# Per-sequence scatter into fixed expert regions, and expert results added straight onto the output rows

## The chip, the cores and the metric

The kernel runs as one program on one core of a Trainium2 chip. The metric is the device time of that program in microseconds (us).

## The reference

A gated block over 8 sequences of 512 rows of 256 values (4096 rows in all) has two halves. The first adds to x an attention over a context of the same size, with 16 heads and a bias made of pairs of boxes; the change only alters the name of the tensor that it writes. The second half is a mixture of 8 experts:

```python
logits = silu(xn @ rw1 + rb1) @ rw2 + rb2          # xn = layernorm(x), 256 -> 1024 -> 8
k_logits, k_index = top_k(logits, 2)
k_prob = softmax(k_logits)
for e in range(8):
    we = sum(where(k_index == e, k_prob, 0.0))
    out = out + we * (silu(xn @ w1[e] + b1[e]) @ w2[e] + b2[e])   # 256 -> 1024 -> 256
x = x + tanh(g_ffn) * out
```

Each row needs two of the eight experts, so 8192 pairs of a row and an expert are computed.

## The kernel before

`program` runs six blocks one after another; each starts when every engine has ended the one before. `box_terms`, `project` and `attend` make the first half. `attend` writes its rows to the DRAM tensor `x1_dram`. The last three are those of the change.

`route` goes over the 8 sequences, four blocks of 128 rows at a time. SyncE (SP) loads the rows. VectorE (DVE) normalizes sequence b+1 (`normalize`, L1263: bn_stats, bn_aggr, a square root on ScalarE, a scaling into `xt`) while TensorE (PE) works on sequence b: eight groups of six matmuls (L1414, `ps_h` has two buffers, so group j waits for the Silu of group j-2), eight transposes of the next sequence's rows (L1404) and 64 narrow matmuls that give the 8 logits of each row (L1424). ScalarE (ACT) runs `deviation(b + 1)`, the square root, ahead of the eight Silus of sequence b (L1379), and loads a function table at each change of function. GpSimd (POOL) keeps the normalized rows of all sequences in `xn` (L1247). SP fills all of `xs_dram` with zeros meanwhile (L1230). After the last logits, one chain on DVE (L1311 to L1356) finds the two experts of every row, their weights, the counts per expert, the first slot of each expert (each is padded to whole tiles of 256 rows, so 2·4096/256 + 8 = 40 tiles are always computed) and each row's two slots. Then POOL issues 64 indirect DMAs (L1253), each of which scatters 128 rows to `xs_dram`.

`experts` goes over the tiles. Per tile SP reads the tile's expert number from SBUF into a register (`value_load`), loads 256 rows and w1 (1 MB, both on the semaphore `rows_in`), b1, w2 (1 MB) and b2. Every fp32 operand is split into a high part (ACT's casts L1549, L1551, L1565 and DVE's L1583) and a low part (DVE L1574, L1576, L1585; w2's on POOL, L1532), and each product is three matmuls. PE turns the rows of the next tile (L1609) between `front(t)` (48 matmuls, L1621) and `back(t - 1)` (48 matmuls, L1636). DVE adds b2 into `yt` (L1594) and POOL stores `yt` to `ys_dram` (L1537). Each engine runs `front(t)`, `back(t - 1)`, `front(t + 1)`, `back(t)`, and so on; SP runs `load_first(t)`, `load_second(t - 1)`. What SP waits for ahead of b2 is

```python
                after(y_ready, t.n - 1)
                sp.dma_start(b2_sb[t.i][:], b2[bass.ds(e, 1)].rearrange("o d -> (o d)").partition_broadcast(P)).then_inc(b2_in[t.i], 16)
```

so SP issues the rows and w1 of tile t+2 (`load_first`) behind the sum of tile t-2.

`combine` loads all 4096 rows, gathers the two results of each row with 64 indirect DMAs (L1664), four blocks deep, does two multiply-adds per block on DVE (L1672, L1675) and stores `out` in eight pieces (L1684).

## Time and profile before

| | us |
|---|---|
| median of 3 runs (lowest, highest) | 2826.31 (2816.91, 2827.03) |
| the profiled execution, its own time | 2824.12 |
| its span, first to last instruction | 2822.5 |
| `route`, first instruction to the first one of `experts` | 1898.2 to 2225.1 |
| `experts`, to the first one of `combine` | 2225.1 to 2726.4 |
| `combine` | 2726.4 to 2822.5 |
| mean granted TensorE clock over the span | 0.908 |

Positions are microseconds from the span's start. The page gives PE as busy 83% of the span, DVE 56%, ACT 46% and POOL 25%; these are means over stages with different limits, so what a stage is worth has to be read from its own window.

### The profile page before, as it was taken

What the parts mean: (1) busy time and instruction counts of PE and PEld (TensorE: products, weight loads), DVE (VectorE), ACT (ScalarE), POOL (GpSimd) and SP (SyncE); (2) the same over time, 40 slices, a digit from 0 to 9 for tenths busy, and PEclk for the clock granted to TensorE, in tenths of its full rate; (3) what the DMA queues carried; (4) which work ended last, traced back from release to release, by engine and by line L of the source; (5) the groups of instructions that cost most, each with busy time, mean ns of one, the idle gap of its engine ahead of it and who ended that gap; (6) DMA issues with size and microseconds to landing.
All of it is one profiled execution on the core that took longest, in us unless ns stands there. A gap on an engine that the chain in (4) does not pass through costs nothing. (4 is left out here: it accounts for less than half of the span.)

```text
span 2822.5 us, 53415 instructions
## 1 busy us (share of the span) xinstructions
PE 2352.0 (83%) x19220; PEld 1771.9 (63%) x19220; DVE 1588.7 (56%) x2619; ACT 1311.3 (46%) x1510; POOL 696.8 (25%) x713
## 2 busy tenths in 40 slices
PE   3599999679999999999999999958990299999950
PEld 2366666456666666666666666637880299999950
DVE  4577777557665666666566666622112166666633
ACT  2333333266555565656555565503330166666620
POOL 0122222222121111212121121000005344444446
PEclk8799999889999999999999999987775599999975
DMA  4334333356555545555555555516002467777744
GB/s 107 123 128 163 128 127 140 135 141 162 142 144 134 131 126 139 151 139 143 134 127 127 138 151 146 115 42 202 0 0 73 154 216 235 234 235 235 235 154 150
DMA packets 390956, 402.91 MB, mean 143 GB/s; under 512 B 76349, under 2 KB 350141, under 8 KB 390717
## 3 DMA queue, kind: packets, MB, share of 16 engines
q1 hardware_dynamic: 381402, 372.86, 46.4%
q0 software_dynamic: 9344, 27.27, 2.7%
q8 instruction: 129, 2.11, 0.3%
q14 instruction: 81, 0.66, 0.1%
HBM read 236.23 MB, written 95.90 MB: 118 GB/s over the span
## 5 line engine op out<-in xcount | busy, mean ns | idle before, releaser
L889 ACT ACTIVATE att_prob<-att_ps_s 128x1024 f32<-128x1024 f32 x256 | 258.8, 1023 | 450.6 <-PE att_ps_s L1075 448.7
L977 DVE SCALAR_TENSOR_TENSOR att_prob<-att_ps_g,att_prob 128x512 f32<-128x512 f32 x512 | 329.7, 686 | 232.4 <-PE att_ps_g L1095 231.6
L432 DVE TENSOR_REDUCE prj_top<-prj_ps_s 128x2 f32<-128x1024 f32 x256 | 296.0, 1216 | 103.0 <-PE prj_ps_s L550 103.0
L846 POOL TENSOR_TENSOR att_dist<-att_cm,centre 128x256 f32<-128x256 f32 x128 | 76.6, 618 | 995.2 <-DVE att_turn L964 960.0
L1109 PE MATMUL att_ps_v<-att_prob,att_v 128*64 128x256 f32 x2048 | 286.1, 401 | 1.1 <-DVE att_acc L986 0.7
L1095 PEld LDWEIGHTS att_ps_g<-att_wide,att_raw 64*128 64x128 f32 x4096 | 276.3, 192 | 15.5
L1095 PE MATMUL att_ps_g<-att_wide,att_raw 64*128 64x128 f32 x4096 | 277.3, 276 | 0.0
L1075 PE MATMUL att_ps_s<-att_q,att_k 64*128 64x256 f32 x2048 | 264.3, 377 | 0.0
L1532 POOL TENSOR_TENSOR ex_w_lo<-ex_w,ex_w_hi 128x2048 fp32r<-128x2048 f32 x40 | 184.5, 4612 | 265.6 <-ACT ex_w_hi L1565 265.6
L1559 ACT ACTIVATE ex_hid<-ex_ps_h,ex_b 128x256 f32<-128x256 f32 x320 | 151.9, 475 | 154.4 <-PE ex_ps_h L1621 147.2
L1075 PEld LDWEIGHTS att_ps_s<-att_q,att_k 64*128 64x128 f32 x2048 | 195.7, 188 | 24.6
L1091 PE MATMUL att_ps_g<-att_ys,att_zs 64*128 64x512 f32 x512 | 141.6, 549 | 61.3 <-DMA att_raw<-att_feat 43.3
L1621 PE MATMUL ex_ps_h<-ex_x_hi,ex_w_hi 128*128 128x256 f32 x640 | 181.9, 284 | 8.7 <-DVE ex_w_lo L1574 5.0
L1636 PE MATMUL ex_ps_y<-ex_w_hi,ex_hid_hi 128*128 128x256 f32 x640 | 182.9, 286 | 1.6 <-issue 1.6
L1621 PE MATMUL ex_ps_h<-ex_x_hi,ex_w_lo 128*128 128x256 f32 x640 | 180.9, 283 | 0.0
L1621 PE MATMUL ex_ps_h<-ex_x_lo,ex_w_hi 128*128 128x256 f32 x640 | 180.7, 282 | 0.0
L1636 PE MATMUL ex_ps_y<-ex_w_lo,ex_hid_hi 128*128 128x256 f32 x640 | 179.7, 281 | 0.0
L1636 PE MATMUL ex_ps_y<-ex_w_hi,ex_hid_lo 128*128 128x256 f32 x640 | 179.7, 281 | 0.0
L1109 PEld LDWEIGHTS att_ps_v<-att_prob,att_v 128*64 128x64 f32 x2048 | 127.1, 139 | 73.8 <-issue 6.3
L1114 PE MATMUL att_ps_x<-att_prob,att_ones 128*32 128x256 f32 x2048 | 166.6, 398 | 0.0
L1574 DVE TENSOR_TENSOR ex_w_lo<-ex_w,ex_w_hi 128x2048 fp32r<-128x2048 f32 x40 | 91.4, 2284 | 99.0 <-ACT ex_w_hi L1549 99.0
L1071 PE MATMUL att_ps_s<-att_negm,att_pick 64*128 64x512 f32 x512 | 129.1, 501 | 17.7 <-ACT att_prob L889 16.7
(238 smaller groups left out, 4887.5 us busy)
## 6 DMA issues: line engine op xcount, KB each, us to landing
ex_w<-in_w SPq DMA_DIRECT2D x80, 1024.0 KB, 6.0
att_raw<-att_feat SPq DMA_DIRECT2D x512, 128.0 KB, 3.4
att_k<-k_rows SPq DMA_DIRECT2D x64, 512.0 KB, 5.6
att_v<-v_rows SPq DMA_DIRECT2D x64, 512.0 KB, 4.2
q_rows<-prj_q_full SPq DMA_DIRECT2D x32, 512.0 KB, 2.7
k_rows<-prj_k_full SPq DMA_DIRECT2D x32, 512.0 KB, 3.5
...
```

Of the source, the lines that this page charges most:

```text
L432: nc.vector.tensor_reduce(top[:, t, 2 * s.j:2 * s.j + 2], ps_s[t % 2][:], op=ALU.max, axis=AX).then_inc(max_done, 1)
L889: nc.scalar.activation(out, ps_s[q % 2][:].rearrange("p e (a s) -> p e a s", a=2), ACT.Exp).then_inc(exp_done, 1)
L977: nc.vector.scalar_tensor_tensor(out=p, in0=ps_g[:, e, :].rearrange("p (h n) -> p h n", h=H), scalar=GEO_MIN, in1=p, op0=ALU.max, op1=ALU. ...
L1075: last = nc.tensor.matmul(ps_s[q % 2][:, e, a * RQ:(a + 1) * RQ], k_sb[u.i][rows[e], 2 * q + a, :], q_sb[u.half][rows[e], 2 * q + a, :], s ...
L1091: nc.tensor.matmul(ps_g[:, e, :].rearrange("p (h n) -> p h n", h=H), zs[u.i][rows[e], :], ys[blk][rows[e], :, at:at + 32], start=True, sto ...
L1095: last = nc.tensor.matmul(ps_g[:, e, :].rearrange("p (h n) -> p h n", h=H)[:, :, 8 * g:8 * g + 8], raws[u.i][rows[e], 4 * (c % 2) + g, blk ...
L1109: last = nc.tensor.matmul(ps_v[64 * e:64 * e + 64, a, :], v_sb[u.i][:, DK * h:DK * h + DK], prob[u.i][:, h, :], start=True, stop=True)
L1114: last = nc.tensor.matmul(ps_x[32 * i:32 * i + 32, 0:RQ], ones[:], prob[u.i][:, 4 * q + i, :], start=True, stop=True)
L1532: nc.gpsimd.tensor_tensor(w2_p[t.i][1][:], w2_sb[t.i][:], w2_p[t.i][0][:].bitcast(F32), ALU.subtract).then_inc(w2_low, 1)
L1559: nc.scalar.activation(hid[:, j, :], ps_h[j % 4][:, 0:SLOT_TILE], ACT.Silu, bias=b1_sb[t.i][:, j:j + 1]).then_inc(h_ready, 1)
L1621: last = nc.tensor.matmul(ps_h[j % 4][:, 0:SLOT_TILE], w1_p[t.i][a][:, k, at], x_p[c][:, k, :], start=n == 0, stop=n == 3 * KD - 1)
L1636: last = nc.tensor.matmul(ps_y[t.i][:, tb, :], hid_p[t.i][a][:, j, tb * P:(tb + 1) * P], w2_p[t.i][c][:, j, :], start=n == 0, stop=n == 3 ...
```

## The change

Three things change. Each expert gets a region of 4096 + 256 rows of `xs_dram`, so a row's slot is its region's start plus the number of earlier rows with that expert. That is known once the row's own sequence is routed: `choose`, `ranks` and `place` run per sequence, and POOL scatters sequence b-1 while PE works on sequence b. The zero fill becomes one padding tile behind each region's last row and one spare tile. Every scattered row carries its weight and its row number as two more values (`ROW` = 258), padding rows carry weight 0 and the row number 4096. Only up to 39 tiles are computed; `tile_row` says where each begins. And `attend` writes its rows to `out`; `experts` multiplies a tile's results by their weights and adds them onto `out` with two indirect DMAs, which leave out rows whose number is beyond 4095. `combine`, `ys_dram` and `x1_dram` are gone.

```diff
-N_TILES = 2 * TOK // SLOT_TILE + E
-SLOTS = N_TILES * SLOT_TILE
+N_TILES = (2 * TOK + E * (SLOT_TILE - 1)) // SLOT_TILE
+REGION = TOK + SLOT_TILE
+SPARE = E * REGION
+SLOTS = SPARE + SLOT_TILE
+ROW = D + 2
 SEP = 9
...
-            sp.wait_ge(zeroed, 1)
-            for i in range(SLOTS // (8 * P)):
-                sp.dma_start(xs_dram[i * 8 * P:(i + 1) * 8 * P, :].rearrange("(t p) d -> p t d", p=P), zeros[:]).then_inc(zero_stored, 16)
-            sp.wait_ge(zero_stored, 16 * (SLOTS // (8 * P)))
+            sp.wait_ge(pad_done, 3)
+            sp.dma_start(xs_dram[SPARE:SPARE + SLOT_TILE, :].rearrange("(t p) d -> p t d", p=P), pad[:]).then_inc(pad_stored, 16)
+            sp.wait_ge(ends_ready, 1)
+            for e in range(E):
+                end = sp.value_load(end_i[0:1, e:e + 1], min_val=REGION * e, max_val=REGION * e + TOK)
+                sp.dma_start(xs_dram[bass.ds(end, SLOT_TILE), :].rearrange("(t p) d -> p t d", p=P), pad[:]).then_inc(pad_stored, 16)
+            sp.wait_ge(pad_stored, 16 * (E + 1))
         @block.gpsimd
         def _(pool):
...
+            def keep(b, i):
                 pool.wait_ge(normed, b * NB + NB)
+                wait(pool, scattered, (b - 1) * (32 * NB))
                 pool.sem_inc(relay, 1)
-                nc.gpsimd.tensor_copy(xn[:, bass.ds(b * NB, NB), :], xt[:]).then_inc(kept, 1)
-            pool.wait_ge(kept, B)
-            pool.wait_ge(slots_ready, 1)
-            pool.wait_ge(zero_stored, 16 * (SLOTS // (8 * P)))
-            for t in range(NT):
                 for c in range(2):
-                    nc.gpsimd.indirect_dma_start(xs_dram, bass.IndirectOffsetOnAxis(slot[:, c, t:t + 1], 0), xn[:, t, :], None
-                                                 ).then_inc(scattered, 16)
+                    nc.gpsimd.tensor_copy(rows[c][i][:, :, 0:D], xt[:]).then_inc(kept, 1)
+                    nc.gpsimd.tensor_copy(rows[c][i][:, :, D + 1].bitcast(I32), token[:, bass.ds(b * NB, NB)]).then_inc(kept, 1)
+            def scatter(b, i):
+                pool.wait_ge(slots_ready, b * 2 + 2)
+                pool.sem_inc(relay, 1)
+                for t in range(NB):
+                    for c in range(2):
+                        nc.gpsimd.indirect_dma_start(xs_dram, bass.IndirectOffsetOnAxis(slot[i][:, c, t:t + 1], 0), rows[c][i][:, t, :], None
+                                                     ).then_inc(scattered, 16)
+            def sequence(b, i):
+                if not is_first(b):
+                    scatter(b - 1, 1 - i)
+                if not is_last(b):
+                    keep(b + 1, 1 - i)
+            keep(0, 0)
+            every_sequence(pool, sequence)
+            scatter(B - 1, 1)
             pool.wait_ge(scattered, 32 * NT)
...
+            def choose(b):
+                done = [b * CHOSEN]
+                def link(ins):
+                    done[0] = done[0] + 1
+                    ins.then_inc(chosen, 1)
+                    dve.wait_ge(chosen, done[0])
+                    dve.sem_inc(relay, 1)
+                dve.wait_ge(l_done, b + 1)
+                nc.vector.tensor_tensor(lg[:], ps_l[:], rb2_sb[:].unsqueeze(1).to_broadcast([P, NB, E]), ALU.add).then_inc(l_ready, 1)
+                dve.wait_ge(l_ready, b + 1)
+                dve.sem_inc(relay, 1)
+                for t in range(NB):
+                    last = nc.vector.max(top[:, t, :], lg[:, t, :])
+                link(last)
+                nc.vector.tensor_tensor(gap[:], top[:, :, 1], top[:, :, 0], ALU.subtract).then_inc(gap_ready, 1)
+                for t in range(NB):
+                    last = nc.vector.max_index(top_i[:, t, :], top[:, t, :], lg[:, t, :])
+                link(last)
+                link(nc.vector.tensor_copy(top_f[:], top_i[:, :, 0:2]))
+                for c in range(2):
+                    last = nc.vector.tensor_tensor(one_hot[c][:], top_f[:, :, c:c + 1].to_broadcast([P, NB, E]),
+                                                   iota_f[:].unsqueeze(1).to_broadcast([P, NB, E]), ALU.is_equal)
+                link(last)
+                nc.vector.tensor_tensor(both[:], one_hot[0][:], one_hot[1][:], ALU.add).then_inc(to_count, 1)
+                dve.wait_ge(to_count, b * 2 + 1)
+                dve.sem_inc(relay, 1)
+                at = upto[:, bass.ds(b * NB, NB + 1), :]
+                for t in range(NB):
+                    link(nc.vector.tensor_tensor(at[:, t + 1, :], at[:, t, :], both[:, t, :], ALU.add))
+                dve.sem_inc(to_count, 1)
...
+            def place(b, i):
+                done = [b * PLACED]
+                def link(ins):
+                    done[0] = done[0] + 1
+                    ins.then_inc(placed, 1)
+                    dve.wait_ge(placed, done[0])
+                    dve.sem_inc(relay, 1)
+                dve.wait_ge(counted, b + 1)
+                dve.wait_ge(kept, b * 4 + 4)
+                dve.sem_inc(relay, 1)
+                link(nc.vector.tensor_tensor(before[:], ps_c[:], base_f[:].unsqueeze(1).to_broadcast([P, NB, E]), ALU.add))
+                for c in range(2):
+                    last = nc.vector.tensor_tensor(one_hot[c][:], one_hot[c][:], before[:], ALU.mult)
+                link(last)
+                for c in range(2):
+                    last = nc.vector.tensor_reduce(slot_f[:, c, :], one_hot[c][:], op=ALU.add, axis=AX)
+                link(last)
+                nc.vector.tensor_copy(slot[i][:], slot_f[:]).then_inc(slots_ready, 1)
+                dve.wait_ge(gap_exp, b + 1)
+                dve.sem_inc(relay, 1)
+                link(nc.vector.tensor_scalar(den[:], gap[:], 1.0, None, ALU.add))
+                link(nc.vector.reciprocal(den[:], den[:]))
+                link(nc.vector.tensor_scalar(den[:], den[:], tg[:], None, ALU.mult))
+                nc.vector.tensor_copy(rows[0][i][:, :, D], den[:])
+                link(nc.vector.tensor_tensor(rows[1][i][:, :, D], den[:], gap[:], ALU.mult))
+                dve.sem_inc(slots_ready, 1)
...
+            def sequence(b, i):
+                if not is_first(b):
+                    choose(b - 1)
+                if not is_last(b):
                     normalize(b + 1)
+                if not is_first(b):
+                    place(b - 1, 1 - i)
+                if not is_last(b):
                     low_rows(b + 1)
-                dve.wait_ge(l_done, b + 1)
...
+            def exponential(b):
+                act.wait_ge(gap_ready, b + 1)
+                nc.scalar.activation(gap[:], gap[:], ACT.Exp).then_inc(gap_exp, 1)
+            def sequence(b, i):
+                for j in range(2):
+                    hidden(b, j)
+                if not is_first(b):
+                    exponential(b - 1)
+                if not is_last(b):
                     deviation(b + 1)
-                for j in range(NH):
-                    act.wait_ge(h_done, b * NH + (j + 1))
-                    if j == 0:
-                        wait(act, l_done, b)
-                    nc.scalar.activation(hid[:, j, :], ps_h[j % 2][:], ACT.Silu, bias=rb1_sb[:, j:j + 1]).then_inc(h_ready, 1)
-                if not last:
+                for j in range(2, NH):
+                    hidden(b, j)
+                if not is_last(b):
                     high_rows(b + 1)
...
+            def ranks(b):
+                pe.wait_ge(to_count, b * 2 + 2)
+                wait(pe, placed, b * PLACED)
+                pe.sem_inc(relay, 1)
+                flat = ps_c[:].rearrange("p t e -> p (t e)")
+                nc.tensor.matmul(flat, below[:], both[:].rearrange("p t e -> p (t e)"), start=True, stop=False)
+                last = nc.tensor.matmul(flat, ones[:], upto[:, bass.ds(b * NB, NB), :].rearrange("p t e -> p (t e)"), start=False, stop=True)
+                if is_last(b):
+                    last = nc.tensor.matmul(ps_n[:], ones[:], upto[:, NT, :], start=True, stop=True)
+                last.then_inc(counted, 1)
+            def sequence(b, i):
+                pe.wait_ge(xn_ready, b + 1)
+                for j in range(NH):
+                    hidden(b, j)
+                    if j == NH // 2 and not is_first(b):
+                        ranks(b - 1)
+                if not is_last(b):
+                    turn(b + 1)
+                logits(b)
...
+                row = sp.value_load(tile_row[0:1, bass.ds(t.n, 1)], min_val=0, max_val=SPARE)
                 after(turned, t.n - 1)
                 after(w1_low, t.n - 1)
-                sp.dma_start(xt[t.i][:], xs_dram[bass.ds(t.n * SLOT_TILE, SLOT_TILE), :].rearrange("(t p) d -> p t d", p=P)
+                sp.dma_start(xt[t.i][:], xs_dram[bass.ds(row, SLOT_TILE), 0:D].rearrange("(t p) d -> p t d", p=P)
                              ).then_inc(rows_in[t.i], 16)
...
-                after(y_ready, t.n - 1)
+                after(y_sum, t.n - 1)
                 sp.dma_start(b2_sb[t.i][:], b2[bass.ds(e, 1)].rearrange("o d -> (o d)").partition_broadcast(P)).then_inc(b2_in[t.i], 16)
+                row = sp.value_load(tile_row[0:1, bass.ds(t.n, 1)], min_val=0, max_val=SPARE)
+                after(added[t.i], t.use * (16 * TB))
+                sp.dma_start(tail[t.i][:], xs_dram[bass.ds(row, SLOT_TILE), D:ROW].rearrange("(t p) d -> p t d", p=P)
+                             ).then_inc(tail_in[t.i], 16)
...
             def store(t):
                 pool.wait_ge(y_ready, t.n + 1)
+                wait(pool, added[1 - t.i], t.before * (16 * TB))
                 pool.sem_inc(relay, 1)
-                pool.dma_start(ys_dram[bass.ds(t.n * SLOT_TILE, SLOT_TILE), :].rearrange("(t p) d -> p t d", p=P), yt[t.i][:]
-                               ).then_inc(stored[t.i], 16)
+                for tb in range(TB):
+                    pool.indirect_dma_start(out, bass.IndirectOffsetOnAxis(tail[t.i][:, tb, 1:2].bitcast(U32), 0), yt[t.i][:, tb, :], None,
+                                            bounds_check=TOK - 1, oob_is_err=False, compute_op=ALU.add).then_inc(added[t.i], 16)
             every_tile(pool, split, store)
             for i in range(2):
-                pool.wait_ge(stored[i], 16 * N_TILES // 2)
+                pool.wait_ge(added[i], 16 * TB * ((N_TILES + 1 - i) // 2))
...
-                wait(dve, stored[t.i], t.use * 16)
+                wait(dve, added[t.i], t.use * (16 * TB))
                 nc.vector.tensor_tensor(yt[t.i][:], ps_y[t.i][:], b2_sb[t.i][:].unsqueeze(1).to_broadcast([P, TB, D]), ALU.add
-                                        ).then_inc(y_ready, 1)
+                                        ).then_inc(y_sum, 1)
+                dve.wait_ge(tail_in[t.i], t.use * 16 + 16)
+                dve.wait_ge(y_sum, t.n + 1)
+                dve.sem_inc(relay, 1)
+                for tb in range(TB):
+                    last = nc.vector.tensor_scalar(yt[t.i][:, tb, :], yt[t.i][:, tb, :], tail[t.i][:, tb, 0:1], None, ALU.mult)
+                last.then_inc(y_ready, 1)
...
-def combine(nc, x1_dram, ys_dram, slot, weight, out):
...
-        slot = m.sb("slot", [P, 2, NT], U32)
-        weight = m.sb("weight", [P, 2, NT])
+                   centre, inv_size, out)
         tile_expert = m.sb("tile_expert", [1, N_TILES], I32)
-        route(nc, x1_dram, rw1, rb1, rw2, rb2, g_ffn, xs_dram, slot, weight, tile_expert)
-        experts(nc, xs_dram, ys_dram, w1, b1, w2, b2, tile_expert)
-        combine(nc, x1_dram, ys_dram, slot, weight, out)
+        tile_row = m.sb("tile_row", [1, N_TILES], I32)
+        route(nc, out, rw1, rb1, rw2, rb2, g_ffn, xs_dram, tile_expert, tile_row)
+        experts(nc, xs_dram, w1, b1, w2, b2, tile_expert, tile_row, out)
...
```

## Rows read from the trace of the kernel before

**Rows 1.** Stretches: length, busy of PE, PEld, DVE, ACT, POOL; clock, DMA share, GB/s.

```profile
1993.27:2018.82 25.55, 25.23 (x121) 22.06 (x121) 4.76 (x16) 9.27 (x12) 1.04 (x1) 0.77 0.00 0
...
2136.34:2225.10 88.76, 0.00 (x0) 0.00 (x0) 0.00 (x0) 0.00 (x0) 62.11 (x66) 0.50 0.27 95
...
2600.00:2700.00 100.00, 100.00 (x853) 100.00 (x852) 63.40 (x60) 67.70 (x92) 46.23 (x17) 1.00 0.73 229
```

**Rows 2.** Timeline, end of `route`: start, length; in brackets idle before and releaser.

```profile
2117.40 0.19 DVE L1291 TENSOR_TENSOR rt_lg<-rt_ps_l,rt_rb 128x32 f32<-128x32 f32 x1 [24.15 <-PE rt_ps_l L1424]
...
2136.34 1.19 POOL L1253 DMA_INDIRECT expert_in<-rt_xn,slot  x1 [62.58 <-DVE tile_expert L1356]
...
2216.17 0.96 POOL L1253 DMA_INDIRECT expert_in<-rt_xn,slot  x1 [0.30 <-issue]
...
2225.13 0.39 SPq L1511 DMA_DIRECT2D ex_xt<-expert_in  x1
```

**Rows 3.** Timeline of `experts` and `combine`: the last result and the last stores.

```profile
2718.72 0.69 DVE L1594 TENSOR_TENSOR ex_yt<-ex_ps_y,ex_b 128x512 f32<-128x512 f32 x1 [6.81 <-PE ex_ps_y L1636]
...
2748.43 71.09 SPq L1684 DMA_DIRECT2D out<-cb_x  x8
```

**Rows 4.** DMA issues of the page: count, KB each, median us to landing.

```profile
expert_out<-ex_yt POOLq DMA_DIRECT2D x40, 256.0 KB, 6.2
...
expert_in<-rt_xn,slot POOLq DMA_INDIRECT x64, 2.4
cb_row<-expert_out,slot POOLq DMA_INDIRECT x64, 2.8
```

**Rows 5.** Timeline of two tiles in the steady part of `experts`, by engine.

```profile
2611.55 0.60 PE L1609 MATMUL ex_ps_t<-ex_ident,ex_xt 128*128 128x128 f32 x4
...
2623.30 0.60 PE L1609 MATMUL ex_ps_t<-ex_ident,ex_xt 128*128 128x128 f32 x4
...
2620.97 1.05 POOL L1537 DMA_DIRECT2D expert_out<-ex_yt  x1
...
2618.01 0.69 DVE L1594 TENSOR_TENSOR ex_yt<-ex_ps_y,ex_b 128x512 f32<-128x512 f32 x1 [1.00 <-PE ex_ps_y L1636]
...
2618.93 0.34 SPq L1522 DMA_DIRECT2D ex_b<-in_b  x1
...
2620.83 0.37 SPq L1513 DMA_DIRECT2D ex_w<-in_w  x1
```

**Rows 6.** The w1 loads of `experts`, 2300 to 2700 us: issue in ns, then landing.

```profile
L1513 SPq DMA_DIRECT2D ex_w<-in_w x33: 372/373/373, 2303.6 to 2679.3; - x33
...
DMA to landing us min/median/max: 5.2/5.7/8.8
```

**Rows 7.** Timeline of one sequence in `route`: DVE, then ACT.

```profile
1993.27 0.19 DVE L1291 TENSOR_TENSOR rt_lg<-rt_ps_l,rt_rb 128x32 f32 x1 [9.57 <-PE rt_ps_l L1424]
1993.91 1.41 DVE L1268 BATCH_NORM_STATS2 rt_stats<-rt_xn 128x6 f32 x4 [0.46 <-issue]
1995.47 0.38 DVE L1272 BATCH_NORM_AGGREGATE rt_mv<-rt_stats 128x2 f32<-128x6 f32 x4 [0.15 <-DVE rt_stats L1268]
...
1995.89 0.30 ACT L1366 ACTIVATE rt_sd<-rt_mv,rt_eps 128x4 f32<-128x4 f32 x1 [12.15 <-DVE rt_mv L1272]
1996.20 1.28 ACT L1379 ACT_TABLE_LOAD   x1
1997.50 1.27 ACT L1379 ACTIVATE rt_hid<-rt_ps_h,rt_rb 128x512 f32<-128x512 f32 x2
1999.95 0.69 ACT L1379 ACTIVATE rt_hid<-rt_ps_h,rt_rb 128x512 f32<-128x512 f32 x1 [1.18 <-PE rt_ps_h L1414]
2001.35 0.69 ACT L1379 ACTIVATE rt_hid<-rt_ps_h,rt_rb 128x512 f32<-128x512 f32 x1 [0.71 <-PE rt_ps_h L1414]
```

**Rows 8.** Two short stretches at the start of `experts`, columns as in rows 1.

```profile
2245.00:2249.00 4.00, 1.22 (x11) 0.98 (x9) 2.99 (x4) 3.65 (x5) 0.00 (x0) 1.00 0.10 16
2249.00:2253.00 4.00, 1.81 (x8) 1.84 (x9) 2.09 (x2) 1.48 (x2) 2.55 (x1) 0.60 1.05 316
```

281 lines of the change are left out of this document (122 added, 159 removed).

## The prediction

> **What bounds the kernel now.** I read the view by stretch first, then the timelines around the borders of the last three blocks, then the landing times of the DMAs. The change leaves the first 1898 us alone. In `route`, PE is busy 25.23 of the 25.55 us of a sequence at a granted clock of 0.77, and DVE and ACT are not [rows 1]: the PE sets the pace there. From the last logits to the first load of `experts`, 107.7 us pass (2117.40 to 2225.13) in which PE has next to nothing: 18.9 us of the chain on DVE, then 64 scatters that POOL issues 1.267 us apart (2136.34 to 2216.17 are 63 steps), then 9.0 us until SP's first load [rows 2]. This stretch is bound by POOL's issue, as the DMA engines are busy 27% of it [rows 1]. In the steady part of `experts` PE is busy without a gap at the full clock [rows 1], 11.75 us a tile (two turns, 2611.55 and 2623.30) [rows 5]. Behind the last sum (2718.72 + 0.69 = 2719.4) comes `combine`, again 64 indirect DMAs and the stores, to the end of the span at 2822.5 [rows 3]. So two stretches of about 100 us each wait for POOL's issue with the PE idle; the change lays the first beside the matmuls of `route`, and turns the second into additions beside those of `experts`.
>
> **The end.** The last sum stands where it stood, moved by what comes before. Behind it: two multiplications by the weight, 0.9 us with their wait (a scaling of 128x256 in `route` starts 0.35 after the one before it, an estimate from the block's four; the row nearest here is the 0.69 of the sum itself, so 0.7 to 1.4), then two additions issued 1.27 apart, and the landing of the second. No addition by DMA is in the trace. A scatter lands in 2.4 us and a gather in 2.8 [rows 4]; an addition reads its row in HBM and writes it, so I bound it by the one and by the two one after the other: 2.4 to 5.2. A store that shared the engines with weight loads took 6.2 [rows 4]; that is a third, higher bound, although in the new order the next w1 load is issued only after the additions. I take the middle, 3.8. The span ends 0.9 + 1.3 + 3.8 = 6.0 us behind the last sum, at 2725.4 instead of 2822.5: **-97.1**.
>
> **One tile fewer.** 39 for 40: **-11.8** [rows 5]. How many tiles hold real rows doesn't matter; padding tiles are computed in full, now as before.
>
> **The end of `route`.** New path from the last logits: `choose` of the last sequence, `ranks`, `place`, eight scatters. `choose` has about ten dependent steps. A small operation takes 0.19, and its follower starts 0.15 later in one case and 0.46 in the other [rows 7]. With 0.15 it comes to 4.5 us (ten times 0.33, and 1.2 for the three maxima, three index searches and one comparison that stand beside the last of each kind); with 0.46 to 7.6. I take 4.5, as the 0.46 stood ahead of the first instruction of a block with a new address, which only the four running sums have. `ranks` 1.0, `place` up to the release 2.7 (seven steps at 0.33 and two paired operations), then seven steps of 1.267 are 8.9, and from the last scatter's start to SP's first load 9.0 as before [rows 2]: 26.1. SP's nine padding stores run beside the scatters, but begin only 0.7 behind `place`, and each of eight needs a register read and an issue: by SP's step from b2 to w1, 1.90 for a read and two issues [rows 5], about 1.3 each, so 10.4 + 2.4 for landing = 12.8 + 0.7 against 8.9 + 2.4; they end last by 2.2, so **28.3** instead of 107.7, **-79.4**. The zero fill that goes away cost nothing: it landed under the matmuls.
>
> **Within `route`.** POOL's work for a sequence (8 scatters, 10.1 us, 2.4 for landing, two copies of 1.04 and two small ones, some 15 us together) fits in a sequence of 25.5 where POOL had 1.04 [rows 1]; it starts behind `place`, some 16 us into a sequence, ends 1 to 2 us into the next, and `normalize` overwrites the rows that POOL copies only some 9 us into that, so 7 to 8 us are to spare. What does reach the PE is ACT. Before, the square root stood ahead of the first Silu; its end, and one table load of 1.28, held the first Silu until 1997.50, and the third ran at 1999.95 [rows 7]. Now the order is Silu, Silu, exponential, square root, Silu, with a table load ahead of each change. The second Silu ends at 1998.8 at the latest [rows 7]; then 1.28 + 0.23 + 1.28 + 0.30 + 1.28 = 4.4, so the third starts at 2003.3, 3.3 late. PE has two buffers and group 4 needs the third Silu's end: before, that end (2000.64) was 0.7 ahead of the end of group 3, just before 2001.35 [rows 7], so the PE loses 2.7. The square root's input isn't later than that: `choose` 4.5, 0.46 + 1.41 + 0.15 + 0.38 for the statistics, at 7 us after the logits, while ACT is ready for it at 2001.6, 8.3 after. `ranks` puts two small matmuls between groups: 0.5. The clock: a stretch in which the PE stood idle for some 5 us went from 1.00 to 0.60 [rows 8], while the new gap is about 3 us. If it falls, about a group and a half of 1.40 runs at half speed: 0 to 2.1, I take 1.1. The rule behind it (the Trainium skill, "TensorE: Matmul & The Clock Gate", Part 1: The HAM clock gate) is that an idle array drops to half its rate and has to be busy for a while to get back; in rows 8 the trace agrees. By that rule alone every gap would cost the 2.1, and the sum would be 6 us higher. Six sequences at 2.7 + 0.5 + 1.1 = 4.3: **+25.8**. The last sequence has no square root (one load less, 1.6 less work): **+1.7**. The start: the weights are issued behind the first rows, and a `Tanh` with its table joins: **+1**.
>
> **Within `experts`.** DVE has 0.9 more per tile of 11.75 us and POOL 1.5 more; they stand idle for 37% and 54% of this part [rows 1], so neither sets the pace. SP is: in `load_second(t)` it now waits until the additions of tile t-2 have landed, and behind this wait stands `load_first(t + 2)`, the rows and w1 for which the PE's turn waits, and after the turn, in order, everything else on PE. Step by step, for the tile whose sum is at 2618.01: POOL is free at 2620.97 [rows 5], second addition at 2622.3, landed 2626.1, SP's step to w1 1.90 [rows 5] and 0.4 for one more register read: w1 issued at 2628.4 (2620.83 before). It lands 5.7 later [rows 6]; the 256 pieces of 8 bytes of the tail ahead of it may cost an engine 16 times at most 47 ns (0.27 times 88.76 us [rows 1] over the 512 rows of 1 KB that each of 16 engines moved), 0 to 0.75, I take 0.5. Landed: 2634.6. Needed: the turn at 2623.30 + 11.75 = 2635.05. Room: 0.4 us, down from 8.5. From there each us late costs the PE 0.5 us a tile, since the ring (turn, split, additions, w1, turn) spans two tiles. With landings from 5.2 to 8.8 [rows 6] and so little room some tiles will stall: I put 0.15 for each of 35, **+5**; with landings of 2.4 it is 0. Three more reads at the start: **+1**.
>
> On the additions a rule of the skill bears (the Trainium skill, "Collectives: The Full Stack", The bandwidth ceiling: the fold count and why AG ≠ RS ≠ AR): a reduction by DMA reads two sources and so moves at about half the rate of a copy. No row here shows it; by it alone the landing would grow only by the transfer itself, to 2.8, and the +5 would be 0.
>
> **The sum.** -97.1 - 11.8 - 79.4 + 25.8 + 1.7 + 1 + 5 + 1 = -153.8. The span 2822.5 becomes 2668.7; with the 1.6 us around it (2824.12) **2670**. The profiled execution is 0.1% below the median 2826.31. What a measurement can tell from no change is about 0.5%, 14 us.
>
> **The rivals.**
> A. The additions land late (6.2, as the stores did, or 5.2): 1 to 2 us beyond the room, 0.5 to 1 us for each of 35 tiles, 18 to 35 instead of 5: 2683 to 2700. For it: 0.4 us of room after a chain of six estimates. Against: w1 doesn't share the engines with them any more. Chance 0.25.
> B. `choose` is slow (0.46 a step): 7.6, so the square root's input comes at 10.0 and not 8.3: 1.7 for six sequences and some 5 us at the end, +15: 2685. For it: one of the two gaps seen. Chance 0.12.
> C. Slower than before: the rows of an addition don't overlap; each of an engine's 8 waits for its own read and write, about 2 us of the 2.4 [rows 4], 16 us a landing. The loop would be 12 us too long, 6 us for each of 35 tiles, +210: 2880. It decides from a landing of 13 us, where 154 us are eaten. Against: gathers and scatters of the same rows overlap. Chance 0.04.
> D. POOL's scatters are not hidden in `route` (they wait for each other's landing, 8 times 2.4 on top), which uses up the 7 to 8 us to spare and adds up to 10 a sequence: 2730. Chance 0.03.
>
> **The numbers.** The forecast's own case has 0.56: from 2652 (no loss by clock -7, no stall -5, short landing and padding -6) to 2684 (clock +6, stalls and a longer `choose` +8). The range takes in A and B together, 2670 + 30 + 15 = 2715, and leaves out C and D and the tails: 2650 to 2715. Faster by over 0.5% are all cases but C: 0.95, with 0.01 for no change and 0.04 for slower.
>
> **What would show it.** The 64 scatters spread over `route` in eights with no stretch of them alone but the last; a sequence of 29 to 31 us; the third Silu of a sequence behind three table loads; 28 us from the last logits to `experts`; tiles 11.75 to 12.2 us apart with the PE's idle time, if any, ahead of L1609's successor; SP waiting for a DMA ahead of the tail load; the end some 6 us behind the last sum. It is wrong if additions land in over 4.5 us, if POOL takes much over 0.96 us to issue one, or if the PE waits in `route` for `to_count`.

## The result, and the profile after

Three runs of the changed kernel take 2746.97 us in the median (2741.50 to 2747.70); the kernel before takes 2826.31. The ratio is 0.971, with a 95% interval from 0.968 to 0.974. The change made the kernel faster, but by 79 us where 156 were forecast, and the range (2650 to 2715) doesn't hold the time.

The profiled execution of the changed kernel has a span of 2746.0 us (own time 2747.70). Cut at SP's first load of `route`, SP's first load of `experts`, and the start of the last sum on VectorE, the spans compare as follows, in us:

| Stretch | before | forecast | after | after less forecast |
|---|---|---|---|---|
| up to `route` | 1898.2 | 1898.2 | 1912.5 | +14.3 |
| `route`, to the first load of `experts` | 326.9 | 276.0 | 283.2 | +7.2 |
| `experts`, to the last sum | 493.6 (40 tiles) | 487.8 (39) | 538.9 (39) | +51.1 |
| last sum to the end | 103.8 | 6.7 | 11.4 | +4.7 |

So the two stretches in which GpSimd issued indirect DMAs alone are gone, nearly as forecast, and two thirds of what is missing lies in the tiles of `experts`. The views follow in that order.

**The route.** The busy time by stretch shows one sequence that answers to the first of [rows 1], from its second Silu to the next one's logits and running sums (the columns are the same).

```profile
2022.38:2050.72 28.34, 25.23 (x127) 21.73 (x126) 9.55 (x46) 11.15 (x15) 9.98 (x12) 0.82 0.10 37
```

GpSimd now has about 10 us of work in a sequence in place of 1.04, and TensorE 25.23 again. The timelines of the end, of GpSimd, VectorE and SP, answer to [rows 2]:

```profile
2164.91 0.19 DVE L1363 TENSOR_TENSOR rt_lg<-rt_ps_l,rt_rb 128x32 f32<-128x32 f32 x1 [14.21 <-PE rt_ps_l L1535]
...
2174.30 0.96 POOL L1303 DMA_INDIRECT expert_in<-rt_rows,rt_slot  x1 [12.78 <-DVEq L1413]
...
2175.17 10.03 SPq L1268 DMA_DIRECT2D expert_in<-rt_pad  x8
2195.68 0.41 SPq L1643 DMA_DIRECT2D ex_xt<-expert_in  x1
```

Only the eight scatters from 2174.30 on stand alone, and 30.8 us pass from the last logits to the first load of `experts`, for 107.7 before. Inside a sequence ScalarE changes its table three times, and TensorE stands idle for it. ScalarE's timeline of the fourth sequence answers to the ACT rows of [rows 7]; under it is TensorE's at the same place:

```profile
2022.38 0.69 ACT L1483 ACTIVATE rt_hid<-rt_ps_h,rt_rb 128x512 f32<-128x512 f32 x1 [1.68 <-PE rt_ps_h L1525]
2023.08 1.28 ACT L1487 ACT_TABLE_LOAD   x1
2024.38 0.21 ACT L1487 ACTIVATE rt_gap<-rt_gap 128x4 f32<-128x4 f32 x1
2024.60 1.28 ACT L1473 ACT_TABLE_LOAD   x1
2025.90 0.30 ACT L1473 ACTIVATE rt_sd<-rt_mv,rt_eps 128x4 f32<-128x4 f32 x1
2026.21 1.28 ACT L1483 ACT_TABLE_LOAD   x1
2027.51 1.26 ACT L1483 ACTIVATE rt_hid<-rt_ps_h,rt_rb 128x512 f32<-128x512 f32 x2
```

```profile
2024.74 0.40 PE L1525 MATMUL rt_ps_h<-rt_xn_hi,rt_rw_lo 128*128 128x512 f32 x1
2028.25 0.50 PE L1525 MATMUL rt_ps_h<-rt_xn_hi,rt_rw_hi 128*128 128x512 f32 x1 [3.10 <-ACT rt_hid L1483]
...
2029.23 0.63 PE L1525 MATMUL rt_ps_h<-rt_xn_hi,rt_rw_hi 128*128 128x512 f32 x1
2029.66 0.63 PE L1525 MATMUL rt_ps_h<-rt_xn_lo,rt_rw_hi 128*128 128x512 f32 x1
```

The gap is 3.1 us (forecast 2.7), and behind it the matmuls start 0.43 us apart, twice what they took ahead of it (0.23 in the same timeline): the clock, granted in full ahead of the gap (1.00 from 2022.5 to 2024.9), was at 0.50 from 2029.2 to 2031.5. That is the lower of its two levels, 1.2 GHz for 2.4, as the forecast allowed for.

**The experts.** By stretch, in the middle of `experts` (the third of [rows 1] is its like), and for GpSimd's additions by tile over 2300 to 2650 us:

```profile
2500.00:2600.00 100.00, 87.41 (x758) 85.84 (x756) 79.61 (x71) 60.78 (x86) 67.11 (x23) 1.00 0.68 206
```

```profile
L1676 POOL DMA_INDIRECT out<-ex_yt,ex_tail x52: 1552/1950/2342, 2308.6 to 2642.2; - x52
...
DMA to landing us min/median/max: 3.1/5.0/6.6
```

TensorE, busy without a gap before, is idle for 13% at the full clock. An addition takes GpSimd 1.95 us and not 0.96, and lands after 5.0. The waits of 2300 to 2650 us name what TensorE and ScalarE lack, and what SP stands before:

```profile
PEld ex_ps_t L1754 <- DMA ex_w<-in_w: 43.0, 25, 2.7
...
ACT ex_w_hi L1704 <- DMA ex_w<-in_w: 17.7, 26, 1.4
...
SPq L1635 <- DMA out<-ex_yt,ex_tail: 176.5, 27, 7.9
```

The sum counts, times and longest wait: 25 of 27 turns wait for w1, 26 of 27 copies for w2, and SP stood before the landing of an addition each time, 6.5 us on average. The timelines of one lap, GpSimd with VectorE, then SP, then ScalarE, answer to [rows 5]:

```profile
2500.37 4.62 POOL L1668 TENSOR_TENSOR ex_w_lo<-ex_w,ex_w_hi 128x2048 fp32r<-128x2048 f32 x1 [3.47 <-ACT ex_w_hi L1704]
...
2501.26 0.69 DVE L1733 TENSOR_TENSOR ex_yt<-ex_ps_y,ex_b 128x512 f32<-128x512 f32 x1 [0.87 <-PE ex_ps_y L1781]
2502.09 3.31 DVE L1739 TENSOR_SCALAR ex_yt<-ex_yt,ex_tail 128x256 f32<-128x256 f32 x2
...
2506.36 2.34 POOL L1676 DMA_INDIRECT out<-ex_yt,ex_tail  x1 [1.37 <-DVE ex_yt L1739]
2509.00 1.55 POOL L1676 DMA_INDIRECT out<-ex_yt,ex_tail  x1 [0.30 <-issue]
```

```profile
2513.22 0.37 SPq L1657 DMA_DIRECT2D ex_tail<-expert_in  x1
...
2515.97 0.37 SPq L1645 DMA_DIRECT2D ex_w<-in_w  x1
...
2517.83 0.37 SPq L1652 DMA_DIRECT2D ex_w<-in_w  x1
```

```profile
2520.99 1.92 ACT L1688 CAST ex_w_hi<-ex_w 128x2048 fp32r<-128x2048 f32 x1 [0.73 <-DMA ex_w<-in_w]
...
2524.20 1.92 ACT L1704 CAST ex_w_hi<-ex_w 128x2048 fp32r<-128x2048 f32 x1 [0.81 <-DMA ex_w<-in_w]
```

Read as a ring: GpSimd's piece of w2 ends at 2504.99; the multiply by the weight ends just behind it, though it has 0.6 us of work; first addition 2506.36, second 2509.00; SP gets past it at 2513.22; w1 is issued at 2515.97 and w2 at 2517.83; ScalarE, which waits for each, copies w2 at 2524.20; GpSimd's next piece but one starts at 2526.20 and ends at 2530.82. That is 25.8 us for two tiles. The distance of two sums is 13.05 us in the median, 13.12 on average.

**The end.** The last sum and the last additions, from the timelines of VectorE and GpSimd, answer to [rows 3]:

```profile
2734.59 0.69 DVE L1733 TENSOR_TENSOR ex_yt<-ex_ps_y,ex_b 128x512 f32<-128x512 f32 x1 [8.29 <-PE ex_ps_y L1781]
2735.42 0.61 DVE L1739 TENSOR_SCALAR ex_yt<-ex_yt,ex_tail 128x256 f32<-128x256 f32 x2
...
2736.92 1.55 POOL L1676 DMA_INDIRECT out<-ex_yt,ex_tail  x1 [6.32 <-DVE ex_yt L1739]
2738.78 1.55 POOL L1676 DMA_INDIRECT out<-ex_yt,ex_tail  x1 [0.30 <-issue]
```

Here GpSimd has no other work, and the same two multiplications take 0.61 us instead of 3.31.

### The profile page after: what moved, and what is told of

Same layout as the page of the kernel before. It is cut to its first block and busy times, and to the rows that moved or that the text cites. A ratio compares the mean times of both kernels' runs of the same rounds, so it can differ in the third digit from the quotient of the medians.

```text
span 2746.0 us, 54132 instructions
## 1 busy us (share of the span) xinstructions
PE 2364.2 (86%) x19150; PEld 1773.7 (65%) x19150; DVE 1684.4 (61%) x2774; ACT 1324.9 (48%) x1516; POOL 758.8 (28%) x714
## 5 line engine op out<-in xcount | busy, mean ns | idle before, releaser
L1080 PEld LDWEIGHTS att_ps_s<-att_q,att_k 64*128 64x128 f32 x2048 | 197.0, 189 | 24.9
L1766 PE MATMUL ex_ps_h<-ex_x_hi,ex_w_hi 128*128 128x256 f32 x624 | 175.2, 281 | 8.7 <-DVE ex_w_lo L1713 5.0
L1676 POOL DMA_INDIRECT out<-ex_yt,ex_tail x78 | 156.7, 2009 | 72.4 <-issue 39.0
L1766 PE MATMUL ex_ps_h<-ex_x_lo,ex_w_hi 128*128 128x256 f32 x624 | 174.8, 280 | 0.0
L1766 PE MATMUL ex_ps_h<-ex_x_hi,ex_w_lo 128*128 128x256 f32 x624 | 174.6, 280 | 0.0
```

The lines of the kernel that those rows point to most:

```text
L1080: last = nc.tensor.matmul(ps_s[q % 2][:, e, a * RQ:(a + 1) * RQ], k_sb[u.i][rows[e], 2 * q + a, :], q_sb[u.half][rows[e], 2 * q + a, :], s ...
L1676: pool.indirect_dma_start(out, bass.IndirectOffsetOnAxis(tail[t.i][:, tb, 1:2].bitcast(U32), 0), yt[t.i][:, tb, :], None, bounds_check=TOK ...
L1766: last = nc.tensor.matmul(ps_h[j % 4][:, 0:SLOT_TILE], w1_p[t.i][a][:, k, at], x_p[c][:, k, :], start=n == 0, stop=n == 3 * KD - 1)
```

## The experiments

Theory **R**: the ring that closes through SP's queue (additions landed, then the tail's load, then rows and weights) is what the tiles lost. Its rival, later called **C**: the held multiply and the slow additions cost the tiles time of their own. For the multiply there were two readings, its place beside GpSimd's piece of w2 (**S**) or its form (**F**). Each kernel was timed against the kernel before on the same chip; ratios are to it. Where a stretch is compared, it comes from each kernel's profiled execution.

**The tail's load moved behind w1.** The tail of tile t - 2 is loaded behind the rows and w1 of tile t.

```diff
 def load_first(t):
     sp.dma_start(xt ...); sp.dma_start(w1_sb ...)
+    load_tail(t - 2)          # with its wait for the additions
     after(h_ready, ...); sp.dma_start(b1_sb ...)
 def load_second(t):
     ...
-    after(added[t.i], ...); sp.dma_start(tail ...)
```

> The tail of tile t-2 is loaded behind the rows and w1 of tile t, instead of ahead of them; nothing else moves. Theory R (ring): the changed kernel's tiles are 13.1 to 13.4 us apart and not 11.75 because SP waits for the additions of tile t-2 ahead of the loads of tile t. Then w1 is issued some 5 us earlier, the turn no longer waits for it, tiles come back to 11.75 to 11.9, and the time falls by 45 to 55 us, to about 2695. Theory P (POOL and DVE): the pace is set by what the additions themselves take there (1.5 to 2.4 us each to issue, 3.1 us for the two multiplications). Then tiles stay at 13 and the time within 5 us.

Measured: 2716.65 us (2714.58 to 2729.54), ratio 0.963 (0.960 to 0.967); median distance of sums 12.45. The turn hardly waits for w1. The waits of 2300 to 2690 us show what came in its place:

```profile
ACT ex_w_hi L1710 <- DMA ex_w<-in_w: 94.4, 30, 5.6
```

b1 and w2 stood behind the moved wait, and w2 is copied as soon as it lands, so ScalarE's copy now waits for w2 in every tile, 3.1 us on average and up to 5.6. The turn's own wait for w1 is down to 4.7 us in all, 8 times, from 43.0. The stretch from the first load of `experts` to the last sum takes 519.8 us for 538.9, so 19 of the 57 us lost there came back, where R had all of them. R had the place right and the size wrong: one of two loads was freed, not both. P, with tiles left at 13 us, falls.

**The multiply as one instruction.** One product with the weight broadcast along the row, in place of two scalings.

```diff
-for tb in range(TB): tensor_scalar(yt[:, tb], yt[:, tb], tail[:, tb, 0:1], mult)
+tensor_tensor(yt, yt, tail[:, :, 0:1].to_broadcast([P, TB, D]), mult)
```

> The two multiplications by the weight (one scalar per partition) become one multiplication of two tensors, with the weight broadcast; the SP order stays as in the change. In the changed kernel the pair takes 3.0 to 3.4 us when POOL's w2 split runs and ends within 0.4 us of the split's end, and 0.61 at the very end where POOL is idle. Theory F (form): the single-source form can't share with POOL and is held until the split ends; the two-source form is not. Then it takes 0.7 to 1.3 us, POOL's first addition starts some 1.3 us earlier, right behind the split, and each tile of 35 gains 0.6 to 0.7: 20 to 25 us less. Theory S (any SBUF work of DVE beside POOL's split is slow): it takes 2 us or more, and the time stays within 5 us.

Measured: 2738.90 us (2735.38 to 2746.70), ratio 0.971 (0.968 to 0.973), the same as the changed kernel's. By line, busy time and mean in ns:

```profile
L1738 DVE TENSOR_TENSOR ex_yt<-ex_yt,ex_tail 128x512 f32<-128x512 f32 x30 | 86.1, 2868 | 4.0
```

The other form of instruction is held as long (2.9 us a tile, the two scalings 2 x 1.475): F falls, S stands.

**Scatters without the sum.** The results are written, not added (so a token keeps only one of its two).

```diff
-... bounds_check=TOK - 1, oob_is_err=False, compute_op=ALU.add)
+... bounds_check=TOK - 1, oob_is_err=False)
```

> The additions become plain scatters to the same rows with the same bounds check: out keeps the last result written to a row, so the sum over experts and the residual are left out. It prices the addition as such. Theory A (the addition costs): each takes 1.55 us or more to issue instead of 0.96 because a sum needs more descriptors, and lands later because it reads first. Then issues go back to about 0.96 and landing from 4.8 to 2.4 to 3.0, the loop of two tiles is 3 us shorter, and the time falls by 45 to 55 us, to the bound by the PE. Theory B (the bounds check, or DVE beside it): issues stay at 1.5 to 2.3; only landing gets shorter, by 1 to 2 us, and the time by 15 to 35 us.

Measured: 2719.18 us (2702.05 to 2727.08), ratio 0.962 (0.958 to 0.967), median distance 12.38. The rows of the additions of the changed kernel (above) read here, over 2300 to 2690 us:

```profile
L1676 POOL DMA_INDIRECT out<-ex_yt,ex_tail x63: 991/1680/1996, 2302.0 to 2689.7; - x63
...
DMA to landing us min/median/max: 2.8/4.3/5.3
```

The sum itself makes the shortest issue 1.55 instead of 0.99 us and the landing 5.0 instead of 4.3. Half of the tile's loss goes away with it (30 us of the stretch of `experts`: 508.9 for 538.9), and half stays. A and B each had a part: the issues are shorter, but with a median of 1.68 us not back at 0.96.

**The output's tensor in the kernel before.** The change also writes the attention's rows straight to `out`; this is the kernel before with that part alone.

```diff
-x1_dram = scratch("x1_rows", [TOK, D])
+x1_dram = out
```

> The kernel before, where the first half writes its rows to the output tensor and the last block reads them from there; all else as before. The changed kernel's profile has its route block 14 us later than before, all of it in the attention block, whose only difference is the tensor written. Theory N (the tensor's place): the attention block takes 1369 us instead of 1355, and the time is 10 to 15 us above before. Theory V (variation from one execution or build to another): it stays within 5 us of before by the median, and single runs spread by about 10 us, as the three of before do (2816.91 to 2827.03).

Measured: 2826.06 us over ten runs, ratio 1.001 (1.000 to 1.003). The part does nothing. Up to `route`, where nothing else is changed, the profiled executions of all kernels here took between 1889 and 1912 us (1898.9 with the tail's load moved and 1899.6 with the table of tails, further down, both writing to `out`): the 14.3 us of the table are the spread of that stretch, with the changed kernel's profiled execution at its upper end.

**A table of tails.** The two columns of all tiles have room of their own, so SP waits for no addition at all; a copy of four numbers per partition takes a tile's columns out.

```diff
+tails = m.sb("tails", [P, N_TILES * TB, 2])
 def load_second(t):
-    after(added[t.i], t.use * (16 * TB))
-    sp.dma_start(tail[t.i], xs_dram[row ..., D:ROW])
+    sp.dma_start(tails[:, t.n * TB ...], xs_dram[row ..., D:ROW])
 def back(t):                                  # VectorE
+    tensor_copy(tail[t.i], tails[:, t.n * TB ...])
```

> The columns with weight and token are loaded into one buffer that has room for all 39 tiles, so that SP never waits for an addition; a small copy on VectorE takes a tile's two columns out of it. Everything else is the changed kernel's, the additions' issue cost and the slow multiply too. Theory R (the ring that closes through SP's queue is the whole loss of the tiles): median distance of sums 11.7 to 11.9 us as before the change, no wait of TensorE's turn for w1 and none of ScalarE's copy for w2 above before's, time 2690 to 2706 us (2747 less 38 x 1.2). Theory C (contention of VectorE, GpSimd and the DMA engines costs the tiles a part of its own): distance 12.2 to 12.5 us and 2712 to 2725 us, with waits of TensorE for VectorE's pieces in place of those for the weights.

Measured: 2684.91 us (2676.89 to 2688.93), ratio 0.951 (0.949 to 0.954): 62 us less than the changed kernel by the medians, 56 by the two ratios. From the first load of `experts` to the last sum it takes 483.6 us for 538.9, 55.3 less. Stretch, then GpSimd's additions, VectorE's multiplications and its copy, by tile (ns, minimum, median, maximum), the landing, and the last tile's copy from the timeline:

```profile
2500.00:2600.00 100.00, 100.00 (x853) 100.00 (x852) 87.13 (x85) 67.13 (x91) 75.41 (x27) 1.00 0.79 235
```

```profile
L1676 POOL DMA_INDIRECT out<-ex_yt,ex_tail x60: 1600/1990/2346, 2298.9 to 2642.4; - x60
L1741 DVE TENSOR_SCALAR ex_yt<-ex_yt,ex_tail x59: 344/352/354, 2309.1 to 2649.9; 128x256 f32<-128x256 f32 x59
L1736 DVE COPY ex_tail<-ex_tails x30: 2394/2597/2598, 2306.3 to 2647.2; 128x4 f32 x29, 128x4 f32<-128x4 f32 x1
...
DMA to landing us min/median/max: 4.2/6.5/8.0
...
2668.71 0.16 DVE L1736 COPY ex_tail<-ex_tails 128x4 f32<-128x4 f32 x1
```

TensorE is busy without a gap, the distance of sums is 11.75 on average (11.56 and 11.95 in turn) as before the change (11.59 and 11.92), and no wait for a weight is left. Yet the additions issue as slowly and land later (6.5), and VectorE is held as long: only now it is the copy of four numbers that takes 2.6 us, and the multiplications behind it 0.35 each; in the last tile, where GpSimd is idle, the copy takes 0.16. R is borne out: slow additions and a held multiply cost nothing once no load stands behind them.

**Bias and weight ahead of the result.** On top of the table, the result leaves PSUM in one pass.

```diff
+wb = b2 * weight                              # before the wait for the result
-yt = ps_y + b2; yt = yt * weight
+yt = ps_y * weight + wb                       # one scalar_tensor_tensor a half
```

> On top of the table of tails: weight times bias is worked out ahead of the result, and the result leaves PSUM in one pass (product and sum), so that no multiply over SBUF stands between the last matmul and the additions. If the slow multiply beside GpSimd's piece of w2 still costs once SP's queue is free of the additions, this is 5 to 20 us faster than the kernel with the table alone; under theory R, in which only SP's queue mattered, the two are the same within 4 us, but the last additions start about 1 us sooner after the last sum.

Measured: 2727.34 us (2719.42 to 2733.55), ratio 0.966 (0.963 to 0.969), 42 us slower than the table alone, which neither theory had. The timeline of GpSimd and VectorE, and TensorE's wait from 2300 to 2650 us:

```profile
2502.39 5.66 POOL L1669 TENSOR_TENSOR ex_w_lo<-ex_w,ex_w_hi 128x2048 fp32r<-128x2048 f32 x1
...
2504.10 3.97 DVE L1734 COPY ex_tail<-ex_tails 128x4 f32 x1
...
PE ex_ps_h L1774 <- DVE ex_x_lo L1716: 24.9, 27, 1.2
```

The first pass over SBUF now comes ahead of the result instead of behind it, meets GpSimd's piece sooner and is held for 3.97 us in place of 2.6; GpSimd's piece itself takes 5.66 for 4.62: it starts at 2502.39, while VectorE's subtraction for w1 runs until 2503.58. VectorE has no time left in a tile, and TensorE waits 0.9 us a tile (24.9 over 27) for its piece of the rows. So the hold can cost a tile 1 us; it depends on where in GpSimd's piece it begins, and on what is queued behind it.

**The multiply on ScalarE.** On top of the table.

```diff
-for tb ...: nc.vector.tensor_scalar(yt ..., tail[:, tb, 0:1], mult)
+for tb ...: nc.scalar.activation(yt ..., Copy, scale=tail[:, tb, 0:1])   # behind the copy of w2
```

> On top of the table of tails: ScalarE multiplies by the weight in place of VectorE. If VectorE's pass over SBUF is what GpSimd holds up, ScalarE's two instructions take about 0.5 us each, beside GpSimd's piece of w2 too, and VectorE's queue is 1.5 to 2.5 us a tile shorter. Against it stands ScalarE's order: the multiply waits for the sum ahead of the next tile's first Silu, which comes 1.5 to 2.5 us later; four buffers of hidden rows cover 2.9 us of it. Expected: within 8 us of the kernel with the table; slower by more than 10 us if the Silu is on the path.

Measured: 2764.95 us (2755.42 to 2779.84), ratio 0.982 (0.978 to 0.985), 80 us slower than the table alone. The first of the waits says why:

```profile
ACT ex_yt L1711 <- DVE ex_tail L1743: 121.0, 25, 4.9
```

ScalarE now waits 4.8 us a tile for the same held copy, with the next tile's Silus behind it. The two multiplications took 0.50 us each, as expected. As the copy was in the way, this run doesn't say what they would cost the whole kernel.

**No exponential.** The changed kernel with the exponential left out of `route` (the weights are others).

```diff
 if not is_first(b):
-    exponential(b - 1)
+    act.wait_ge(gap_ready, b); act.sem_inc(gap_exp, 1)
```

> The changed kernel with the exponential left out of the route (the difference of the two logits stands in its place, so the weights are others). The prediction put all that choosing adds inside a sequence at 4.3 us, of it 1.6 for a table load and the exponential. If that is so, the route becomes 8 x 1.5 = 12 us shorter (271 instead of 283 us) and the kernel 2735 us. Rival: the two table loads are hidden behind the matmuls, and nothing changes (2743 to 2750 us). Second rival: the longer gap is also what holds TensorE's clock low, and the route comes out 20 us or more shorter (under 2727 us).

Measured: 2718.50 us (2711.86 to 2727.38), ratio 0.964 (0.962 to 0.967). `route` takes 270.5 us (1889.29 to 2159.79) for 283.2: 12.7 less, as the forecast's 1.6 a sequence has it. The time is below the 2735 of the expectation, and below the 2727 under which it had set the rival of the clock. But the two profiled spans differ by 36 us (2709.8 for 2746.0), of which 23 lie ahead of `route` and belong to the spread told above; `route` itself shows the 12.7.

**The weight from a Silu.** On top of the table: the sigmoid of the difference is its Silu divided by it, so one table serves both.

```diff
-activation(gap, gap, Exp)
+activation(sig, gap, Silu, bias=-1e-6)
-den = tg / (1 + gap); rows[0] = den; rows[1] = den * gap
+den = tg * sig / (gap - 1e-6); rows[1] = den; rows[0] = tg - den
```

> The table of tails, and the weight taken from a Silu (the Silu of the difference of the logits, divided by the difference, is its sigmoid) in place of the exponential, so that no table load is added to a sequence. If the 13 us that leaving the exponential out took off the route are the table load and what waits behind it, the route is again 270 to 273 us in place of 283 to 285 and the kernel 2672 us (2668 to 2678), 13 less than the table alone. Rival: what the run without an exponential saved came from its other weights or from a lucky execution; then 2682 to 2688 us.

Measured: 2678.34 us (2668.99 to 2686.26, six runs), ratio 0.949 (0.946 to 0.951). `route` takes 274.4 us for the 284.8 of the table alone: 10 less, not 13. ScalarE's timeline of a sequence:

```profile
2007.31 0.29 ACT L1489 ACTIVATE rt_sig<-rt_gap,rt_shift 128x4 f32<-128x4 f32 x1
...
2011.00 0.30 ACT L1475 ACTIVATE rt_sd<-rt_mv,rt_eps 128x4 f32<-128x4 f32 x1 [2.10 <-DVE rt_mv L1341]
```

The third table load is gone, but now the square root waits 2.1 us for VectorE's statistics, which stand behind `choose`. This is the fastest kernel of the study, at 0.975 of the changed one (2678.34 to 2746.97). It and the table alone have intervals that overlap, so the Silu's own gain is shown by `route`, hardly by the whole time.

**No multiply, then no multiply and no sum.** Back to the changed kernel and its SP queue. The first leaves the multiply out (unweighted results are added), the second also writes instead of adding: what the forecast had taken for granted in the ring.

```diff
-for tb ...: tensor_scalar(yt ..., mult); last.then_inc(y_ready, 1)
+dve.sem_inc(y_ready, 1)
 # the second also:
-... compute_op=ALU.add)
+... )
```

> The changed kernel with the multiply by the weight left out (results are added without their weights); SP's queue as in the changed kernel. The ring of two tiles measured 26.1 us and the prediction's own assumptions allowed 23.5. If 1.3 us of it is the multiply held up beside GpSimd's piece of w2, additions start 0.1 us behind that piece, the distance of sums falls from 13.05 to about 12.4 us and the time to 2722 us. Rival: GpSimd holds the next VectorE pass over SBUF, the cast of the hidden rows, just as long, and that lies on TensorE's path; then the gain is lost again and the time is 2738 to 2750 us.

> As the last, and the results are written by plain scatters in place of additions (multiply and sum left out): what the prediction took for granted, an instruction of about 1 us and a landing of about 3.8 us right behind GpSimd's piece. If the two mis-sized prices are the whole overrun of the ring, it closes within two tiles again: distance of sums 11.75 to 11.9 us, no wait of the turn for w1, time 2695 to 2705 us. Rival: something else in the ring (w1's landing, SP's own pace) is late too, and the distance stays at 12.2 us or more, 2712 us or above.

Measured: 2736.73 us (2723.80 to 2741.78), ratio 0.968 (0.965 to 0.972), and 2718.43 us (2714.16 to 2726.23), ratio 0.963 (0.960 to 0.967); median distances 12.80 and 12.64. Both came out near the rivals' numbers (2738 to 2750, and 2712 or above). In the first the additions start 0.2 us behind GpSimd's piece, as expected, and land after 6.4 instead of 5.0:

```profile
L1676 POOL DMA_INDIRECT out<-ex_yt,ex_tail x52: 1547/1824/2522, 2308.2 to 2645.4; - x52
...
DMA to landing us min/median/max: 4.6/6.4/7.7
```

So SP is released no sooner, 8.4 us behind the end of GpSimd's piece (2509.77 to 2518.15) where the changed kernel has 8.2, and the mean distance is 13.04 for 13.12. The rival had another reason: the cast of the hidden rows is held somewhat (0.92 us in the mean for 0.69), but the only wait of TensorE from 2300 to 2650 us is still that for w1 (37.4 us, 22 times). Nor does the multiply count without the sum: the stretch of `experts` is 508.9 us with it (scatters without the sum, above) and 510.1 without. GpSimd, SP and ScalarE in the second run:

```profile
2505.90 4.61 POOL L1668 TENSOR_TENSOR ex_w_lo<-ex_w,ex_w_hi 128x2048 fp32r<-128x2048 f32 x1 [4.85 <-ACT ex_w_hi L1704]
2510.68 1.26 POOL L1676 DMA_INDIRECT out<-ex_yt,ex_tail  x1 [0.16 <-issue]
2512.24 1.27 POOL L1676 DMA_INDIRECT out<-ex_yt,ex_tail  x1 [0.30 <-issue]
```

```profile
2517.98 0.37 SPq L1657 DMA_DIRECT2D ex_tail<-expert_in  x1
...
2522.58 0.37 SPq L1652 DMA_DIRECT2D ex_w<-in_w  x1
```

```profile
2529.09 1.92 ACT L1704 CAST ex_w_hi<-ex_w 128x2048 fp32r<-128x2048 f32 x1 [0.83 <-DMA ex_w<-in_w]
```

The additions do start at once behind GpSimd's piece, and the second one 1.56 behind the first and not 2.64. But SP gets past them 5.7 us later, where it was 4.2, and then the lap goes on as in the changed kernel: 4.6 to w2's issue, 6.5 to its copy, 6.6 to the end of the piece (2535.7). That is 25.2 us for two tiles. Start and issue were here as forecast, the landing was not: with 3.8 us in place of 5.7 the lap would be 23.3, just within the 23.5 of two tiles (an estimate from these rows). Issued earlier, the scatters are sooner beside the 2 MB of weights that SP had issued shortly before, and land no sooner; that this is why they take 5.7 us is my reading of the order of issues, and no run separates it.

## Why the prediction missed

**The end of `route`** was right in kind: -76.9 in place of -79.4 (30.8 us for 28.3). SP's padding stores end last, as forecast. Of the 2.5 us more, 1.2 are `choose`, `ranks` and `place`: 9.4 us from the logits to the first scatter, for the 8.2 of the forecast (4.5 + 1.0 + 2.7). Most of the rest is the landing of the padding stores, 4.1 us in the median for 2.4.

**Within `route`** the step held too: scatters in eights, sequences of 27.9 to 31.4 us (29 to 31 forecast), three table loads in the forecast's order, the gap 2.8 to 3.1 us for 2.7, and the clock at its lower level behind the one shown. From one sequence's logits to the next the first six take 4.5 us more than before in the mean, for the 4.3 of the sum; that is short of the 5.3 of a full 2.1 for the clock behind every gap. `route` outside its end takes 252.4 us for the forecast's 247.7, so +4.7. Of that 2.5 lie in the last sequence, which takes 4.2 more (28.6 for 24.3) where 1.7 were forecast, 1.3 in the other six and 0.9 ahead of the first logits. The run without an exponential gives its own share back as forecast (12.7 us for 8 times 1.6).

**The end** was mis-sized by 4.7 us: the first addition starts 2.3 behind the start of the last sum, for 1.6 (0.7 + 0.9); the second follows after 1.86, for 1.3; and the span ends 7.2 behind that, for 3.8. This last part is not the price of the sum: with plain scatters the span ended 8.9 us behind the second (2707.50 to 2716.4). What it is made of isn't shown.

**Within `experts`** is where the forecast failed. It had the mechanism, down to the queue and the rate: SP's wait for the additions, w1 behind it, 0.4 us of room, and beyond it half a microsecond a tile for each one late. The step that failed is that room: it put SP past the additions 5.1 us behind GpSimd's piece of w2 (1.3 + 3.8), and it was 8.2 (2504.99 to 2513.22). Its term was +5 and +1, and it measured +57 (538.9 for 493.6 less the 11.8 of **one tile fewer**, a term that can't be told apart from it). All of it is in the distances of the sums, 38 with a mean of 13.12 for 11.62 before; from the first load to the first sum it is 40.3 us in both. Two of the signs that it named for being wrong came true: additions landed in over 4.5 us (5.0) and took GpSimd much over 0.96 us to issue (1.95). In the forecast's own terms:

- *"second addition at 2622.3"*, 1.3 us behind GpSimd's piece: it was 4.0 (1.37 idle for the held multiply, 2.64 from one addition to the next). The multiply was costed by VectorE's share of idle time (37%), but it falls into GpSimd's piece of w2, and there VectorE's passes over SBUF wait. Before the change only passes that read PSUM fell there: the sum at 2618.01 took 0.69 beside GpSimd's piece, and said nothing of this. The hold moved the additions, but it was not what cost the time: without the multiply they start at once, land later, and SP is released after 8.4 us.
- *"landed 2626.1"*, 3.8 behind: it was 4.2, so this, the most doubted of the estimates, was close in the steady tiles, but when the additions started sooner it was 6.1 (2512.07 to 2518.15), and 5.7 for scatters without the sum. It isn't a fixed price: it grew as the start moved forward, and ate what was won there.
- *SP's step*: 2.75 us to w1 for 2.3. *w1's landing* was shorter, 5.3 us in the median for 6.2 (5.7 + 0.5).
- *The ring closes through w1 and the turn*: it closes through w2 as well, which SP issues 1.9 us behind w1, which takes 6.4 us to ScalarE's copy, and without which GpSimd's next piece doesn't start. The forecast followed only the load whose wait ends first. In the timeline of before a w2 load was issued at 2613.79 and its copy due at 2626.1 (one at 2614.40, and 11.75 on); with the same 6.1 us for the landing it had some 6 us to spare, less than the turn's 8.5, and the forecast didn't follow it. By the forecast's own 1.3, 3.8 and 2.3 this lap would still have closed: with the measured 1.9 + 6.4 + 2.0 + 4.6 behind them it is 22.3 us of 23.5. So the missed branch doesn't explain why the tiles stalled, but why freeing w1 alone gave back 19 us of the 57, and freeing both 55.

In sum: w1 was issued 11.0 us behind the end of GpSimd's piece, where 7.4 were forecast and 7.8 allowed. Of the 3.2 us beyond the room w1's shorter landing gave back 0.9. By the forecast's own rule the 2.3 left cost 1.2 us a tile; 1.5 was measured on average (13.12 for 11.62). Rival A had the same mechanism with too small a price: it added 1 to 2 us of landing and left the rest of the way to w1 at its forecast, so its 2700 was passed too. What is shown is that the wait for the additions in SP's queue cost the tiles their time: without it 55 of the 57 us are back, with the slow issue and the late landing still there. The sum's own share is 30 us, by the scatters without it. Why the plain scatters that are left land in 5.7 us and not 3.8 stays open. The remaining 14.3 us of the miss lie ahead of `route`, in the unchanged part, and are within its spread.

The Trainium skill, "SBUF — State Buffer", Who interferes with whom, states that VectorE and GpSimd share one pair of ports under an exclusive lock, which a VectorE instruction may find taken for the whole of a GpSimd instruction. The runs agree: a copy of four numbers per partition took 2.6 us beside GpSimd's piece of w2 (4.62 us) and 0.16 with GpSimd idle. By that rule the multiply could have been forecast to end with GpSimd's piece, as it does within 0.4 us (2505.40 for 2504.99).
